# Three expert duos summed by TensorE in PSUM, the last batch's shared products behind the experts, eight staging buffers

**Profiler page.** How to read it: one execution, slowest core, us unless ns; L and a number is a source line. 1 busy time by engine, 2 the same in 40 slices (tenths; PEclk the granted TensorE clock), 3 DMA queues, 4 the chain that set the end, 5 groups by cost and what they waited for, 6 DMA issues and landing times.

```text
span 1055.4 us, 15931 instructions
## 1 busy us (share of the span) xinstructions
PE 969.9 (92%) x5232; PEld 798.0 (76%) x5232; DVE 770.7 (73%) x1543; ACT 672.7 (64%) x1294; POOL 586.8 (56%) x282
## 2 busy tenths in 40 slices
PE   3899999999999999999999999999999989889830
PEld 2688888888888888888888888888888769656520
DVE  3787877777787778777877887787777765953255
ACT  2577777777777777777777777777777755323313
POOL 4376656665666566656665666566656410155524
PEclk9899999999999999999999999999999995899975
DMA  6036000000000000000000000000000009129867
GB/s 218 1 129 241 31 1 11 0 30 0 10 0 30 0 10 0 30 0 10 9 21 0 10 20 10 2 8 0 0 0 1 1 13 282 35 54 280 232 184 239
DMA packets 28124, 56.70 MB, mean 54 GB/s; under 512 B 4416, under 2 KB 18752, under 8 KB 27200
## 3 DMA queue, kind: packets, MB, share of 16 engines
q1 hardware_dynamic: 25024, 51.89, 14.9%
q0 software_dynamic: 3072, 4.46, 2.2%
HBM read 41.13 MB, written 15.20 MB: 53 GB/s over the span
## 4 chain that ended last, share of the span: by engine, by line
PE 86%; DVE 6%; DMA 3%; ACT 2%; POOL 1%; issue 1%; SPq 0%; ACTq 0%; POOLq 0%; DVEq 0%
PE ps_o L426 17%; PE ps_qk L354 16%; PE ps_s L404 16%; PE ps_t L415 11%; PE ps_vy L393 8%; PE ps_vy L371 8%; PE ps_t L638 2%; PE ps_qk L579 2%; DMA sums<-ey,add_row 2%; PE ps_qk L561 1%; DMA acc<-in_xT 1%; POOL xg L1358 1%; PE ps_o L656 1%; PE ps_vy L656 1%; PE ps_qk L486 1%
## 5 line engine op out<-in xcount | busy, mean ns | idle before, releaser
L1279 POOL TENSOR_TENSOR qk_rot<-qk_rot,rope 128x1024 f32<-128x1024 f32 x62 | 155.5, 2508 | 192.0 <-ACT qk_rot L713 192.0
L688 ACT ACTIVATE prob<-ps_s,neg_max 128x512 f32<-128x512 f32 x256 | 177.3, 693 | 71.7 <-DVE neg_max L887 71.6
L1275 POOL TENSOR_TENSOR qk_lo<-qk_rot,qk_hi 128x1024 fp32r<-128x1024 f32 x62 | 148.7, 2399 | 83.9 <-DVE qk_hi L918 83.9
L704 ACT CAST pT_hi<-ps_t 128x512 fp32r<-128x512 f32 x256 | 151.0, 590 | 46.1 <-PE ps_o L426 30.2
L900 DVE TENSOR_TENSOR pT_lo<-ps_t,pT_hi 128x512 fp32r<-128x512 f32 x256 | 170.4, 683 | 10.2 <-ACT pT_hi L704 3.6
L887 DVE TENSOR_REDUCE neg_max<-ps_s 128x1 f32<-128x512 f32 x256 | 174.9, 683 | 0.6 <-PE ps_s L404 0.6
L1281 POOL TENSOR_TENSOR qk_rot<-qk_rot,qk_cos 128x1024 f32<-128x1024 f32 x62 | 157.5, 2540 | 4.9
L415 PE MATMUL ps_t<-consts,prob 128*128 128x128 f32 x1024 | 154.3, 274 | 5.3 <-issue 2.5
L415 PEld LDWEIGHTS ps_t<-consts,prob 128*128 128x128 f32 x1024 | 125.4, 141 | 34.0 <-issue 5.6
L354 PE MATMUL ps_qk<-x_hi,wqk_lo 128*128 128x512 f32 x256 | 103.1, 403 | 15.4 <-DVE x_lo L900 11.8
L404 PE MATMUL ps_s<-qk_hi,qk_lo 128*128 128x512 f32 x256 | 111.8, 437 | 5.0 <-DVE qk_lo L900 3.8
(11 more groups left out here) (203 smaller groups left out, 2108.8 us busy)
## 6 DMA issues: line engine op xcount, KB each, us to landing
sums<-x SPq DMA_DIRECT2D x6, 1408.0 KB, 13.8
wgu<-in_wgu SPq DMA_DIRECT2D x12, 704.0 KB
wd<-in_wd SPq DMA_DIRECT2D x16, 352.0 KB
wqk_raw<-in_wqk SPq DMA_DIRECT2D x8, 512.0 KB, 3.3
passed<-sums SPq DMA_DIRECT2D x16, 256.0 KB, 4.8
routed<-sums SPq DMA_DIRECT2D x16, 256.0 KB, 6.0
acc<-in_wgu SPq DMA_DIRECT2D x4, 704.0 KB
acc<-in_xT SPq DMA_DIRECT2D x4, 512.0 KB, 11.2
```

The costliest lines, as they stand in the source:

```text
L688: nc.scalar.activation(prob[n % 2][:, i, :], ps_s[i % 2][:], ACT.Exp, bias=neg_max[:, n % 2, i:i + 1], accum_out=row_sum[:, n % 2, i:i + 1 ...
L704: nc.scalar.copy(pT[j % 2][0][:], ps_t[j % 2][:]).then_inc(pT_hi, 1)
L1275: return nc.gpsimd.tensor_tensor(out, whole, hi.bitcast(F32), ALU.subtract)
L1279: nc.gpsimd.tensor_tensor(qk_rot[:], qk_rot[:], rope[:, 1], ALU.mult).then_inc(qk_sined, 1)
```

**Old kernel.**

| what | us |
|---|---|
| time, median of 3 runs | 1047.86 |
| the profiled execution's own time | 1057.21 |
| its span | 1055.4 |
| first duo on VectorE in the chain of waits (`eh`, L1208) | starts 945.40 |
| a duo slot of TensorE with no shared product (988.82 to 991.65) | 2.83 |
| last product of the last duo on TensorE (L656) | starts 1011.22, 1.08 |
| six adds of 128x512 on VectorE (L1244, from 1018.31) | 4.40 |
| VectorE from one couple's last sum to the next (1043.36 to 1045.10) | 1.74 |
| last couple's last sum on VectorE in the chain of waits (L1251) | starts 1048.58 |
| granted TensorE clock, 980 to 1000 / 1000 to 1020 / 1020 to 1040 | 0.96 / 0.84 / 0.50 |

**Reference program.**

```python
buf = jnp.zeros((E * C + 1, h), x.dtype).at[slot].set(x[tok_idx])
xb = buf[:E * C].reshape(E, C, h)
gu = jnp.einsum('ech,ehf->ecf', xb, w_gate_up)
g, u = jnp.split(gu, 2, axis=-1)
act = jax.nn.silu(g) * u
yb = jnp.einsum('eci,eih->ech', act, w_down)
yflat = jnp.concatenate([yb.reshape(E * C, h), jnp.zeros((1, h), yb.dtype)], axis=0)
y_pairs = yflat[slot].reshape(T, K, h)
out = jnp.einsum('tk,tkh->th', topk_w.astype(x.dtype), y_pairs)
gu_s = x @ ws_gate_up
gs, us = jnp.split(gu_s, 2, axis=-1)
out = out + jax.nn.silu(gs) * us @ ws_down
...
x = _layernorm(x + _L0_ffn_ref(x, ...), axis=-1)
```

**Patch.** The last three duos (13 to 15) are no longer scattered: VectorE and ScalarE scale their rows into two parts (`late_ey`), VectorE makes tables that hold a one where a row belongs to a token (`marks`, in the buffer of the batches' `x`), and TensorE multiplies the two and sums six products for each tile in PSUM; VectorE adds that to the couple. Two sets of 6 and 7 scatters are left. The last batch's up products move behind slots 16 to 18 and its down products behind 20 and 21. Both sets are read back through eight stages (four of them in `acc`), GpSimd adds the two regions of a set to one another, and VectorE adds each set to `x1`. Buffers of the routing share their place with the new ones.

```diff
-FIRST_SET = range(0, DUOS - 3, 2)
+LATE = 3
+SCATTERED = DUOS - LATE
+FIRST_SET = range(0, SCATTERED - 1, 2)
...
-NEXT_STEPS = [("up", 2, 2), None, None, ("down", 2, 0), None, ("down", 2, 1), None, ("up", 3, 0), None, ("up", 3, 1), None, ("up", 3, 2), None, None, ("down", 3, 0), ("down", 3, 1)]
+STEP_AT = {-1: ("up", 2, 2), 2: ("down", 2, 0), 4: ("down", 2, 1), 16: ("up", 3, 0), 17: ("up", 3, 1),
+           18: ("up", 3, 2), 20: ("down", 3, 0), 21: ("down", 3, 1)}
+LATE_AT = {17: range(2), 18: range(2, 6), 21: range(6, 8)}
...
+            for r_set, size in enumerate((len(FIRST_SET), SCATTERED - len(FIRST_SET))):
+                sp.wait_ge(summed[r_set], 16 * size)
+                for k in range(COUPLES):
+                    rows, _ = couple(k)
+                    if r_set == 0 and k == STAGES:
+                        sp.wait_ge(e_down, 2 * RING)
+                    if r_set:
+                        sp.wait_ge(based[0], k + 1)
+                    for r in range(2):
+                        first = r_set * SET_ROWS + r * REGION + rows.start
+                        sp.dma_start(stage(k)[:, r, :].rearrange("p (t d) -> p t d", d=D),
+                                     by_tile(sums[first:first + 2 * P, :])).then_inc(staged[k], 16)
...
+            def sum_late(k):
...
+                for t in range(2):
+                    cols = slice((k % 2 * 2 + t) * P, (k % 2 * 2 + t + 1) * P)
+                    for n in range(SCATTERED, DUOS):
+                        for part in (1, 0):
+                            mm = pe.matmul(late_bank(k)[:, t * D:(t + 1) * D], marks(n, k // 2)[:, cols],
+                                           late_ey[n - SCATTERED][part][:], start=n == SCATTERED and part == 1,
+                                           stop=n == DUOS - 1 and part == 0)
+                mm.then_inc(late_summed, 1)
...
+            def mark_rows(n, piece):
+
+                tiles = slice(piece * QT, (piece + 1) * QT)
+                nc.vector.tensor_tensor(marks(n, piece).rearrange("p (t j) -> p t j", j=P),
+                                        lane[:].unsqueeze(1).broadcast_to([P, QT, P]),
+                                        late_row[:, n - SCATTERED, tiles].unsqueeze(2).broadcast_to([P, QT, P]),
+                                        ALU.is_equal).then_inc(rows_marked, 1)
...
+            def add_set(r_set, k):
+
+                _, tiles = couple(k)
+                dve.wait_ge(paired, r_set * COUPLES + k + 1)
+                dve.wait_ge(sh_added, k + 1)
+                if r_set:
+                    dve.wait_ge(based[0], k + 1)
+                into = x1[:, tiles, :].rearrange("p t d -> p (t d)")
+                nc.vector.tensor_tensor(into, into, stage(k)[:, 0, :], ALU.add).then_inc(based[r_set], 1)
...
+                if s == DUOS + 2:
+                    for k in range(2):
+                        add_set(0, k)
+            for k in range(2, 6):
+                add_set(0, k)
...
+                if k == 2:
+                    for u in range(6, 8):
+                        add_shared(u)
+                    for u in range(6, 8):
+                        add_set(0, u)
                 if k < COUPLES:
-                    dve.wait_ge(f_based, k + 1)
-                    nc.vector.tensor_tensor(routed[:, 0, tiles, :], routed[:, 0, tiles, :], routed[:, 1, tiles, :],
-                                            ALU.add).then_inc(f_sum, 1)
+                    add_set(1, k)
+                    dve.wait_ge(late_summed, k + 1)
+                    dve.wait_ge(based[1], k + 1)
+                    into = x1[:, tiles, :].rearrange("p t d -> p (t d)")
+                    nc.vector.tensor_tensor(into, late_bank(k)[:], into, ALU.add).then_inc(f_sum, 1)
...
+            def pair(r_set, k):
+                pool.wait_ge(staged[k], 32 * (r_set + 1))
+                nc.gpsimd.tensor_tensor(stage(k)[:, 0, :], stage(k)[:, 0, :], stage(k)[:, 1, :], ALU.add).then_inc(paired, 1)
+
+            for i in range(len(SH_CHUNKS)):
+                shared_low(FIRST_UPS + 1 + i)
+                for k in range(3 * i, min(3 * i + 3, COUPLES)):
+                    pair(0, k)
             for k in range(COUPLES):
-                _, tiles = couple(k)
-                pool.wait_ge(based, 2 * (k + 1))
-                pool.wait_ge(sums_in[k], 32)
-                nc.gpsimd.tensor_tensor(routed[:, 1, tiles, :], routed[:, 1, tiles, :], x1[:, tiles, :],
-                                        ALU.add).then_inc(f_based, 1)
+                pair(1, k)
```

More of the change, by code:

```diff
@@ L44 @@
 CLEARINGS = SETS * SET_ROWS // (ZERO_ROWS * P)
-FIRST_SET = range(0, DUOS - 3, 2)
-SET_OF = [0 if n in FIRST_SET else 1 for n in range(DUOS)]
-PLACE = [SET_OF[:n].count(SET_OF[n]) for n in range(DUOS)]
+LATE = 3
+SCATTERED = DUOS - LATE
+FIRST_SET = range(0, SCATTERED - 1, 2)
+SET_OF = [0 if n in FIRST_SET else 1 for n in range(SCATTERED)]
+PLACE = [SET_OF[:n].count(SET_OF[n]) for n in range(SCATTERED)]
 EY_RING = 4
 STAGES = 4
+PIECE = 4
 TOP = 8
@@ L62 @@
 PASSES = ((1, 0), (0, 1), (0, 0))
-NEXT_STEPS = [("up", 2, 2), None, None, ("down", 2, 0), None, ("down", 2, 1), None, ("up", 3, 0), None, ("up", 3, 1), None, ("up", 3, 2), None, None, ("down", 3, 0), ("down", 3, 1)]
+STEP_AT = {-1: ("up", 2, 2), 2: ("down", 2, 0), 4: ("down", 2, 1), 16: ("up", 3, 0), 17: ("up", 3, 1),
+           18: ("up", 3, 2), 20: ("down", 3, 0), 21: ("down", 3, 1)}
+SLOTS = max(STEP_AT) + 1
+LATE_AT = {17: range(2), 18: range(2, 6), 21: range(6, 8)}
 FIRST_UPS = 2 * len(SH_CHUNKS) + 2
@@ L135, in layer @@
         sh = pair_of("sh", [P, len(SH_CHUNKS), S])
-        logits = sb("logits", [P, TILES, E])
         group_max, group_kept = [sb(n, [P, TILES, GROUPS]) for n in ("group_max", "group_kept")]
@@ L144, in layer @@
         weight = sb("weight", [P, TILES, E])
-        left = [sb(f"left{i}", [P, S]) for i in range(2)]
         lists = sb("lists", [P, CAP])
@@ L156, in layer @@
         ey = [sb(f"ey{i}", [P, D]) for i in range(EY_RING)]
-        experts_only = ExitStack()
-        scope[0] = experts_only
+        routing_only = ExitStack()
+        scope[0] = routing_only
+        logits = sb("logits", [P, TILES, E])
+        left = [sb(f"left{i}", [P, S]) for i in range(2)]
+        routing_only.close()
+        scope[0] = ctx
+        late_ey = [pair_of(f"late_ey{i}", [P, D]) for i in range(LATE)]
+        late_row = sb("late_row", [P, LATE, TILES])
+        ones, lane = sb("ones", [P, P]), sb("lane", [P, P])
         wgu = [sb(f"wgu{i}", [P, 2, DC, 2 * I]) for i in range(RING_EARLY)] + \
@@ L162, in layer @@
         wd = [sb(f"wd{i}", [IW, 2, IJ, D]) for i in range(RING)]
-        experts_only.close()
-        scope[0] = ctx
-        routed = sb("routed", [P, 2, TILES, D])
         table = nc.dram_tensor("table", (T, XW), F32, kind="Internal").ap()
@@ L218, in layer @@
         summed = [sem(f"summed{i}") for i in range(SETS)]
-        staged = [sem(f"staged{i}") for i in range(STAGES)]
-        based = sem("based")
-        sums_in = [sem(f"sums_in{k}") for k in range(COUPLES)]
+        staged = [sem(f"staged{k}") for k in range(COUPLES)]
+        paired, based = sem("paired"), [sem(f"based{i}") for i in range(SETS)]
+        ones_set, rows_set, rows_marked, late_hi, late_summed = sem("ones_set"), sem("rows_set"), sem("rows_marked"), sem("late_hi_s"), sem("late_summed")
         f_raw = sem("f_raw")
-        f_based, f_shift = sem("f_based"), sem("f_shift")
+        f_shift = sem("f_shift")
         f_sum, f_stats, f_std, f_rstd, f_done = sem("f_sum"), sem("f_stats"), sem("f_std"), sem("f_rstd"), sem("f_done")
@@ L241, in next_step @@
         def next_step(s):
-            return NEXT_STEPS[s + 1] if -1 <= s < len(NEXT_STEPS) - 1 and NEXT_STEPS[s + 1] else ("", 0, 0)
+            return STEP_AT.get(s, ("", 0, 0))
         def there(base, n, of=HEADS):
@@ L250, in of_head, with stage, marks, late_bank @@
             return weights[:].rearrange("p c (part h n) -> p c part h n", part=2, h=2)[:, :, :, head, :]
+        def stage(k):
+            part = passed[:, k] if k < STAGES else acc[:, (k - STAGES) // 2, (k - STAGES) % 2 * 4 * D:((k - STAGES) % 2 + 1) * 4 * D
+                                                       ].rearrange("p (r d) -> p r d", r=2)
+            return part
+        def marks(n, piece):
+            at = (n - SCATTERED) * PIECE + piece
+            return x[at // 6][:, at // 3 % 2, at % 3 * S:(at % 3 + 1) * S]
+        def late_bank(k):
+            return (ps_s + ps_t + [ps_vy, ps_o])[k] if k < 6 else ps_qk[:, k - 6, :]
         def couple(k):
@@ L676, in _ @@
             pe.wait_ge(rows_done, 1)
-            for s in range(-1, DUOS + 2):
+            def sum_late(k):
+                if k == 0:
+                    pe.wait_ge(rows_marked, LATE * PIECE)
+                    pe.wait_ge(e_scaled0, DUOS)
+                    pe.wait_ge(xgT_done, DUOS)
+                    pe.wait_ge(ehT_done, DUOS)
+                    pe.wait_ge(e_hidden, DUOS)
```

(69 more changed lines are left out.)

**Forecast.** TensorE's chain among the duos, then scatters 13 to 15, bound the stretch behind the attention. Last duo 995, second set's first pair 1014, VectorE to 1036.5, plus 5.2: 1042 against 1055.4, 13 us less; predicted 1035 us, range 1028 to 1044.

**Outcome.** Slower: a run takes 0.74% more time than it did.

| kernel | median us (runs) | ratio to before, 95% interval |
|---|---|---|
| changed, first measured | 1056.45 (5) | 1.0074 [1.0038, 1.011] |
| changed, measured again | 1054.16 (10) | 1.0052 [1.0017, 1.0086] |
| before, beside these | 1047.9 (5) and 1048.07 (31) | |

The account below looks back on a forecast made before the run.

Parts of the forecast that it names:

- First step: In the duos: three ups, two downs and a wait leave, some 18 us; last duo's products near 995 instead of 1011.
- Second step: End of the duos: scatter 12, the last left, lands near 996 to 1000, some 30 us before scatter 15's end.
- Third step: GpSimd behind the duos: three low parts and sixteen pair sums, 1.3 to 1.7 us each; second set's first pair near 1014.
- Fourth step: VectorE at the end: eight couples at 2.45 us plus 2.9 us, to 1036.5; then 5.2 us to 1042.
- The strongest way to slower: Behind the duos: GpSimd and VectorE slow each other, waits chain, TensorE half clock; end slips 17 us, about 1052; slower 0.05.

**Why the prediction was wrong.**

Below, the duos' stretch runs from GpSimd's first gather of a duo's rows to the last duo's down product on TensorE, the middle stretch from there to the end of VectorE's first add that takes the second set of sums, and the last stretch from there to the end. The late sums are the last three duos' results, which TensorE sums instead of a scatter; the moved products are those of the last batch's shared expert.

**The main cause.** The moved products saved almost nothing where they left, since the transfers of the weights set the pace there, and cost time where they went, since the scatters that could have hidden them are gone. The duos' stretch took 74.6 and 76.7 us in two traces, 78.8 before; the middle one 24.2 and 24.3, 22.2 before; and the last one, where VectorE now adds the late sums, 27.7 twice, 20.9 before. That is 4.6 and 6.8 us more in the traces, and 6.1 and 8.5 us more in the medians. Neither half does it alone: with the late sums alone the kernel took 1046.99 us and with the move alone 1049.49, against 1048.07 before and 1054.16 with both.

The forecast had the end 108 us behind the first gather. It came 18 us later, and 20 us in the second trace: 13 and 15 of them in the duos, 3.4 between the last duo and the second set's first pair sum on GpSimd, and 1.8 from there on.

**First step: with the shared products gone, the last duo ends near 995 instead of 1011.** Wrong, and the largest miss. The prediction saw DMA full and still gave TensorE's time back. Counted from the first gather it forecast 61.5 us; measured were 74.6 and 76.7, against 78.8 before, and even these 2 to 4 us are not clear of the noise, for six traces with the products moved lie between 73.2 and 81.4. The duos are paced by the transfers: from 20 to 60 us behind the first gather the DMA share was 1.01 in both kernels, at 282 GB/s before and 279 in the changed one, and TensorE was idle for none of these 40 us before and for 5.7 in the changed kernel. With the later weights mostly left out the same program reached 62.7 us, about what had been forecast, and the whole kernel 1041.86 us, 12.3 us less. The shared products between the duos had filled time in which the weights came.

**Second step: the last scatter left lands near 996 to 1000,** 63 to 67 us behind the first gather. Wrong: it was issued 73.4 and 75.4 us behind it in the two traces, 74.4 with the late sums alone and 72.8 before (70.0 with the move alone). The prediction gives no working for it but the 7 us at which the last three scatters before follow one another. Those ran beside reads of the first set. Among the duos, beside the weight loads, the scatters of one set start 10 us apart; with the later weights mostly left out, 6 to 7. It isn't that DMA was fuller there, for the share was 0.97 and 1.10 around the scatters at 7 us; what in the weight loads holds the scatters up is not shown.

**Third step: the first pair of the second set some 19 us behind the last duo, with GpSimd beginning at once.** Short by 3.4 us: the pair was ready 22.4 us behind it in both traces. The moved products are a chain that can start only when TensorE is done with the duos: product, gate, multiply, next product, then ScalarE's split, which ScalarE's program puts behind the next gate, then GpSimd's low part (what the split leaves over), with the pair sums (of a set's two regions) behind that. The first product was multiplied at 998.10 and split only from 1001.88. GpSimd stood idle for 4.5 us after the last scatter.

This chain is what the two halves of the change do to each other. With the late sums alone VectorE's first add of the second set ended 13.0 us behind the last duo's product, 9.2 us less than before: three scatters fewer is worth that much. With the products moved as well it was 24.2 us. Of the 11.2 us between, 8.2 lie on GpSimd between the last scatter and the second set's first pair (22.4 us against 14.1): 4.5 us idle and 4.7 us of low parts, less about 1 us of waits for data that the other kernel has. Another 3.5 us are no more than the last scatter coming 1.2 us ahead of the last duo's product instead of 4.7; VectorE's add gives back 0.5.

Taking a link away did not give its time back. With GpSimd's pair sums of the first set ahead of the low parts the pair came 4 us sooner, but VectorE's adds beside GpSimd's sums took longer (4.24 us for the first of the second set, 1.75 in the change), and the middle stretch still took 23.6 us. With the second set ahead of two low parts it took 17.0 us in the trace. The times of 1051.92 and 1052.19 us are 3.2 and 4.9 us above the kernel before beside them, against 6.1 us for the change, a difference that the noise covers. The order on VectorE, whose adds stand behind the last moved product, was not tried by itself.

**Fourth step: from that pair on VectorE sets the end, at 2.45 us a couple and 2.9 us in between, and 5.2 us to the end.** Right in its mechanism, and near in size: 27.7 us were forecast, 29.5 measured, twice. A couple takes 2.48 us; VectorE's first two adds of the second set, beside GpSimd's sums, take 1.75 and 1.42 us where 0.73 was forecast, which is most of the 1.8 us. Counted from the end of the first of these adds the stretch is 27.7 us, 6.8 us more than before: the adds from PSUM lengthen each of eight couples by 0.75 us, in no other engine's shadow, four more adds take 2.4 us and the slower second add 0.7, while the kernel before spent some 2.5 us there in waits. With the late sums alone it is 5.8 us more than before, against the 9.2 won in the middle, which leaves about 3 us in the trace and 1 us in the medians: level with before.

**The strongest way to slower** was named with 5% for slower and priced at about 1052 us, near the result. That the price came near is luck. It put 17 us on waits behind the duos (GpSimd and VectorE slowing each other, the low parts behind the last scatter, the pairs behind the low parts, TensorE at half clock), and these are in the trace but explain about 5 us against the forecast; the 13 to 15 us of the weights are not in it. TensorE's clock cost nothing to be seen: it was granted 0.50 in the moved down products (from 1016.12) and in the last two late sums (from 1027.94), whose products start 0.21 us apart against 0.12 from 1001 to 1012 at a granted 1.00, but VectorE didn't wait for them, for it was busy without a gap from 1020.25 on.

**What to carry to other kernels.**

Where DMA is full in a stretch, work taken off the engine that looks busy there comes back as a wait; ask how long the bytes take and what hides below them before moving it away. Work moved behind a stage should be followed link by link through the in-order programs that it enters, since what stands behind it on each engine waits too. Price a transfer by rows from the stretch in which it will run: these scatters started 7 us apart beside reads of the sums and 10 us apart beside weight loads. And before a gain of a few us is read from two traces, see how far several traces of the same program lie apart.

**What the hardware showed that was not expected.**

VectorE's adds of two SBUF operands took 0.69 us in the kernel before while GpSimd had no sums to do, and 1.2 to 1.8 us beside GpSimd's sums in the changed kernel. With the pair sums ahead of the low parts one took 4.24 us, and with the low parts shortened as well one took 6.68 us, while GpSimd ran six sums of about 1.25 us without a pause; both ended 0.5 us after GpSimd paused. The add that reads PSUM and SBUF took 0.69 us in the same stretches. So one add can wait for several of GpSimd's instructions in a row. It need not: in the changed kernel GpSimd also ran without a pause from 1018.94 to 1027.26, and an add that began at 1020.25 took 1.75 us. What decides between the two is not shown.

The Trainium skill, "SBUF — State Buffer", section "SBUF: two separate sides", says that VectorE and GpSimd share a pair of ports, which is locked for a whole instruction by whichever starts first, and that a VectorE operation with two SBUF inputs takes part in this against a GpSimd operation that reads SBUF. The 0.69 us of the PSUM adds agrees, and so does a lengthened add; that one add can wait for several GpSimd instructions in a row is what the 6.68 us show beyond it.
